# A fused transformer block: who reads k and r from a shared bank, and how attention B is divided in the last batches

**Trace summary.** The page is one execution under the profiler, slowest core; times in us unless marked ns, Lnnn a source line. Parts: engine busy times, 40 slices in busy tenths (PEclk is TensorE's granted clock), DMA queues, the critical chain, the costliest instruction groups (busy, mean ns, idle before and its releaser), DMA issues.

```text
span 1055.5 us, 21055 instructions
## 1 busy us (share of the span) xinstructions
PE 955.3 (91%) x8119; PEld 516.9 (49%) x8119; DVE 671.1 (64%) x1488; ACT 765.6 (73%) x879; POOL 422.4 (40%) x306
## 2 busy tenths in 40 slices
PE   5987889999999999999999999999999999798863
PEld 3775535455554545455454545455454545233222
DVE  5666537577675847577675857667675746856433
ACT  4555666878787787878787787878787787485850
POOL 3757252625343352625343352624443351403000
PEclk9999999999999999999999999999999999898985
DMA  5102222223131322223131322223131222232310
GB/s 169 29 12 91 61 69 83 80 75 107 52 114 47 91 74 79 90 71 110 54 112 48 83 78 82 91 71 111 48 103 51 71 81 81 70 91 75 95 41 15
DMA packets 67057, 80.62 MB, mean 76 GB/s; under 512 B 13313, under 2 KB 39810, under 8 KB 66946
## 3 DMA queue, kind: packets, MB, share of 16 engines
q1 hardware_dynamic: 66946, 79.15, 25.5%
HBM read 16.19 MB, written 20.97 MB: 35 GB/s over the span
## 4 chain that ended last, share of the span: by engine, by line
PE 68%; ACT 14%; DVE 9%; issue 3%; POOL 2%; SPq 1%; DMA 1%; ACTq 0%; DVEq 0%
PE PS L1457 18%; PE PS L1274 8%; PE PS L1413 7%; ACT work L599 6%; PE PS L1276 5%; PE PS L1275 5%; PE PS L1330 4%; PE PS L1381 3%; PE PS L1269 3%; PE PS L1374 3%; PE PS L1351 3%; PE PS L1368 2%; ACT hn L626 2%; PE PS L1430 2%; PE PS L1473 2%
## 5 line engine op out<-in xcount | busy, mean ns | idle before, releaser
L599 ACT ACTIVATE work<-PS 128x2048 f32<-128x2048 f32 x208 | 390.6, 1878 | 2.4 <-issue 0.6
L1457 PE MATMUL PS<-work,v 128*32 128x512 f32 x2048 | 278.2, 616 | 6.3 <-DVE U L974 5.2
L593 ACT ACTIVATE work<-PS 128x512 f32<-128x512 f32 x256 | 152.0, 597 | 163.2 <-PE PS L1276 161.0
L398 POOL TENSOR_TENSOR rs<-ve,half_neg 128x4 f32<-128x4 f32 x64 | 65.3, 1021 | 384.7 <-DVE ve L818 384.7
L411 POOL TENSOR_TENSOR work<-work,q_rcp 128x1024 f32<-128x1024 f32 x64 | 121.9, 1905 | 122.7 <-DVE q_rcp L870 122.7
L1274 PE MATMUL PS<-wqk,h1h 128*128 128x512 f32 x256 | 122.7, 479 | 25.7 <-ACT gate L640 13.4
L1413 PE MATMUL PS<-q_st,k_st 32*128 32x512 f32 x832 | 105.6, 496 | 1.8 <-ACT work L599 0.3
L1276 PE MATMUL PS<-wqk,h1l 128*128 128x512 f32 x256 | 102.3, 400 | 0.0
L1275 PE MATMUL PS<-wqk,h1h 128*128 128x512 f32 x256 | 102.2, 399 | 0.0
L867 DVE TENSOR_REDUCE q_sum<-work 128x16 f32<-128x1024 f32 x64 | 77.7, 1214 | 12.0 <-ACT work L593 11.8
L1330 PEld LDWEIGHTS PS<-work 128*64 128x64 f32 x2048 | 65.2, 138 | 41.0 <-ACT work L593 33.9
(11 more groups left out here) (144 smaller groups left out, 1589.3 us busy)
## 6 DMA issues: line engine op xcount, KB each, us to landing
qkv_scratch<-qkv_sb SPq DMA_DIRECT2D x16, 768.0 KB, 3.6
k_st<-k_hi SPq DMA_DIRECT2D x128, 64.0 KB, 2.1
k_st<-k_lo SPq DMA_DIRECT2D x128, 64.0 KB, 2.1
q_st<-q_hi SPq DMA_DIRECT2D x128, 64.0 KB, 2.1
q_st<-q_lo SPq DMA_DIRECT2D x128, 64.0 KB, 2.1
parted<-U SPq DMA_DIRECT2D x64, 128.0 KB, 2.8
xa<-in_attn_a_x SPq DMA_DIRECT2D x16, 256.0 KB, 2.9
xr<-in_attn_a_x SPq DMA_DIRECT2D x16, 256.0 KB, 3.1
```

The costliest lines, as they stand in the source:

```text
L398: pool.tensor_tensor(rs[:, :], ve[:, :], half_neg[:, :], ALU.pow).then_inc(rstd[n].sem, 1)
L593: act.activation((EQ, EK)[r // 2][c % 2][:, (r % 2) * 512:(r % 2) * 512 + 512], PS[:, bank, :], ACT.Exp)\
L599: act.activation(probs[n % 2], PS[:, 0:4, :], ACT.Exp).then_inc(z["s_exp"].sem, 1)
L1457: mm = pe.matmul(PS[32 * h:32 * h + 32, 6, :], v_flat[p][:, kc, at:at + 32], probs[n % 2][:, h, :], start=(n % 8 == 0), stop=(n % 8 == 7), ...
```

**Old kernel.**

| | before |
|---|---|
| time, median of 3 runs | 1057.42 us (1057.36 to 1058.03) |
| the profiled execution | 1057.29 us, span 1055.5 us |
| TensorE busy | 955.3 us, 91% |
| ScalarE busy | 765.6 us, 73% |
| VectorE busy | 671.1 us, 64% |
| GpSimd busy | 422.4 us, 40% |
| chain that ended last | TensorE 68%, ScalarE 14%, VectorE 9% |
| granted TensorE clock, mean | 0.972 of full speed |

**Task.**

```python
x = x + attn_a(layernorm(x))   # 16 heads of 64; softmax of q over its 64 channels, of k over the tokens;
                               # context = q^T k (64 x 64 per head), out = context applied to v, then w_out and b_out
x = x + ffn(layernorm(x))      # mixes each token with the one before it
x = x + attn_b(layernorm(x))   # 16 heads of 8, rotary embedding, ordinary softmax(q k^T / sqrt(8)) v, then W_O
x = x + ffn(layernorm(x))      # the same weights as the first ffn

def ffn(x):
    xr = mu_r * x + (1 - mu_r) * x_prev
    xk = mu_k * x + (1 - mu_k) * x_prev
    return sigmoid(xr @ W_r.T) * (square(relu(xk @ W_k.T)) @ W_v.T)
```

**Patch.**

- ReLU of k, in the pipeline, moves from ScalarE to VectorE. r is copied by VectorE from bank 4 to `r_sb`, and ScalarE computes the tanh of the gate from there. What TensorE waits for at bank 4 is the copy.
- The transposes and the k and r products of the FFNs are issued right after the scores of their sub-step, ahead of the weighing of values, and where a transpose or a context falls in the same sub-step it goes ahead of them. Context chunk 1 moves from sub-step 8 to 10.
- The second FFN's layer norm, in steps with attention A, is applied by GpSimd in two passes, where ScalarE had done it in four instructions.
- The last three batches of attention B (`LATE` on) are transposed to tokens, divided there and transposed back; the others still go by DMA and `parted`.
- Step 16 keeps four score tiles in one exponential; from step 17 on they are split in two as before.

The diff, without the declarations and the lines that only moved (`ffn_T`, `kq_T`, `ffn_k` and `ffn_r` stood between `context(a, 0)` and `ffn_v`):

```diff
@@ -210,15 +214,19 @@
         ("k_in0", 128), ("k_in1", 128), ("q_in0", 128), ("q_in1", 128),
-        ("s_mm", 16), ("s_exp", 16), ("pv", 16), ("pv_sb", 2), ("c_in", 64), ("c_rcp", 1), ("u_T", 2), ("u_norm", 4),
+        ("s_mm", 16), ("s_exp", 16), ("pv", 16), ("pv_sb", 2), ("u_T", 2), ("u_norm", 4),
         ("ct_ps", 1), ("ct_sb", 1), ("o_mm", 1), ("x2_in", 16), ("x3_ok", 1), ("out_st", 16))})
+att[0].update(c_in=sig("b_c_in", 64), c_rcp=sig("b_c_rcp"))
 sh_mm, sh_exp = sig("sh_mm", 16), sig("sh_exp", 16)
...
 FUSED = NB + 4
-SPLIT_FROM = NB - 3
+SPLIT_FROM = NB - 2
+LATE = NB - 3
@@ -230,7 +238,7 @@
         return Places(c1=8, T=2, M=3, Y=4, h1T=5, h3T=3, pb=4, hT1=8, k1=10, r1=11, kT=12, qT=13, v1=14, mid=5)
-    return Places(c1=8, T=2, M=3, Y=4, h1T=5, h3T=0, pb=3, hT1=7, k1=9, r1=10, kT=11, qT=12, v1=13, mid=5)
+    return Places(c1=10, T=2, M=3, Y=4, h1T=5, h3T=0, pb=3, hT1=7, k1=9, r1=10, kT=11, qT=12, v1=13, mid=5)
@@ -331,7 +339,7 @@
             stack_q(z, b, 1)
-        if there(e):
+        if there(e) and e < LATE:
             part_values(z, e, 1)
@@ -433,6 +442,16 @@
+    def ln3_apply(j):
+        _, mom, _, rs = stats[3]
+        hold(pool, ffn[1]["hT"], j - 1)
+        pool.tensor_tensor(hn2[:, :, :], x3[:, :, :], mom[:, 0, :].unsqueeze(2).to_broadcast([P, NC, D]),
+                           ALU.subtract).then_inc(sub3.sem, 1)
+        hold(pool, rstd[3], j)
+        hold(pool, sub3, j)
+        pool.tensor_tensor(hn2[:, :, :], hn2[:, :, :], rs[:, :].unsqueeze(2).to_broadcast([P, NC, D]),
+                           ALU.mult).then_inc(ln[3].sem, NC)
@@ -517,6 +536,8 @@
             rsqrt_var(3, e)
+        if E and not draining(i):
+            ln3_apply(e)
         if L:
@@ -640,12 +661,18 @@
+    def gates_copied(f, j, k):
+        hold(act, f["r_sb"], k)
+        act.activation(f["gate_sb"][:, :, :].rearrange("p c d -> p (c d)"), r_sb[:, :], ACT.Tanh, scale=0.5)\
+           .then_inc(f["gate"].sem, 1)
...
-    def cT_copy(z, j):
-        hold(act, z["ct_ps"], j)
+    def cT_copy(z, j, k):
+        hold(act, z["ct_ps"], k)
+        hold(act, z["o_mm"], j - 1)
         act.activation(cT[:, :], PS[:, 4, :], ACT.Copy).then_inc(z["ct_sb"].sem, 1)
@@ -725,10 +752,12 @@
                 exp_half(a, n, not B)
-            if B and A:
+            if B and b < SPLIT_FROM:
                 exp_scores(z, b, n)
-            if B and not A:
+            elif B:
                 exp_scores_split(z, b, n)
+            if n == 2 and E and e >= LATE:
+                cT_copy(z, e, e - LATE)
             if n == 2 and S:
@@ -744,22 +773,14 @@
                 scale_mu(f1, s)
-            if n == at.k1 and S:
-                hold(act, f2["act"], e - 1)
-                relu(f1, s)
-            if n == 8 and E and not draining(i):
-                ln_apply(3, e, x3, hn2)
             if n == 9 and E and not draining(i):
...
                 hold(act, f1["x"], s - 1, 1)
-                gates(f1, s)
-            if n == 11 and E:
-                hold(act, f1["act"], s)
-                relu(f2, e)
+                gates_copied(f1, s, s - 2)
             if n == 12 and E:
                 hold(act, f2["x"], e - 1, 1)
-                gates(f2, e)
+                gates_copied(f2, e, e)
@@ -904,6 +925,14 @@
+    def relu(f, j):
+        hold(dve, f["k"], j)
+        dve.tensor_scalar(k_relu[:, :], PS[:, 4, :], 0.0, None, ALU.max).then_inc(f["relu"].sem, 1)
+    def r_copy(f, j):
+        hold(dve, f["r"], j)
+        dve.tensor_copy(r_sb[:, :], PS[:, 4, :]).then_inc(f["r_sb"].sem, 1)
@@ -967,18 +996,20 @@
         hold(dve, z["pv"], b, 8 * u + 8)
-        if z is att[0]:
+        if z is att[1]:
+            hold(dve, z["u_T"], b, u - 1)
+        elif b <= LATE:
             hold(dve, z["c_in"], b - 1)
         else:
-            hold(dve, z["u_T"], b, u - 1)
+            hold(dve, z["u_T"], b - 1 - LATE)
         dve.tensor_copy(U[u][:, :], PS[:, 6, :]).then_inc(z["pv_sb"].sem, 1)
-    def normalise(z, b, u):
+    def normalise(z, k, u):
         src = PS[:, 7, :].rearrange("p (c h r) -> p c h r", c=NC, h=8)
-        hold(dve, z["u_T"], b, u + 1)
+        hold(dve, z["u_T"], k, u + 1)
         dve.reciprocal(den_rcp[:, :, :], src[:, :, :, 1]).then_inc(z["u_norm"].sem, 1)
-        hold(dve, z["u_norm"], b, 2 * u + 1)
+        hold(dve, z["u_norm"], k, 2 * u + 1)
         dve.tensor_tensor(c_tok[:, :, 64 * u:64 * u + 64].rearrange("p c (h d) -> p c h d", h=8),
@@ -1094,6 +1125,8 @@
             split_h3(l)
+        if E and e >= LATE:
+            normalise(z, e - LATE, 1)
         if L and draining(i):
@@ -1104,7 +1137,7 @@
             q_sums(a, 0)
-        if E:
+        if E and e < LATE:
             divide(z, e)
@@ -1122,14 +1155,14 @@
             ln_norm(1, s, x1, hn1)
+        if B and draining(i):
+            pv_copy(z, b, 0)
         if E and draining(i):
             ln_norm(3, e, x3, hn2)
-        elif E:
-            ln_shift(3, e)
         if A and not E:
...
             q_sums(a, 2)
-        if B:
+        if B and not draining(i):
             pv_copy(z, b, 0)
@@ -1139,9 +1172,15 @@
             rope_sum(z, l)
+        if S:
+            hold(dve, f2["act"], e - 1)
+            relu(f1, s)
         if A and E:
...
             q_sums(a, 2)
+        if S:
+            hold(dve, f2["gate"], e - 1)
+            r_copy(f1, s)
         if E and draining(i):
@@ -1151,7 +1190,15 @@
             split_kq(z, l, 0)
+        if E:
+            hold(dve, f1["act"], s if S else NB - 1)
+            relu(f2, e)
+        if L:
             split_kq(z, l, 1)
+        if E:
+            hold(dve, f1["gate"], s if S else NB - 1)
+            r_copy(f2, e)
+        if L:
             norm_maxima(l)
@@ -1165,6 +1212,8 @@
             add_gated(f2, e, x3, out_sb)
+        if B and b >= LATE:
+            normalise(z, b - LATE, 0)
         if at_batch(i, NB + 1):
@@ -1564,16 +1613,62 @@
                 if B and n == at.r1 + 1:
-                    hold(pe, f1["gate"], s)
+                    hold(pe, f1["r_sb"], s - 2)
                 if E and n == 12:
...
                 if E and n == 13:
-                    hold(pe, f2["gate"], e)
+                    hold(pe, f2["r_sb"], e)
                 proj_half(a, p, n, not B)
-            if B and A:
+            if B and b < SPLIT_FROM:
                 scores(z, b, n)
-            if B and not A:
+            elif B:
                 scores_split(z, b, n)
+            if n == 9 and E:
+                if S:
+                    hold(pe, f1["mix"], s)
+                elif L:
+                    hold(pe, p_ev, l)
+                else:
+                    hold(pe, z["u_norm"], e - LATE)
+                ffn_T(f2, 3, e)
+            if n == at.kT and L:
+                if E:
+                    hold(pe, f2["mix"], e)
+                else:
+                    hold(pe, f1["mix"], s)
+                kq_T(z, l, 0)
+            if n == at.qT and L:
+                hold(pe, z["split"], l, 2)
+                kq_T(z, l, 1)
+            if n == at.c1 and A:
+                hold(pe, ph_exp, a, 8)
+                context(a, 1)
+            if n == at.k1 and S:
+                if A and B:
+                    hold(pe, ph_exp, a, n + 1)
+                elif there(a + 1):
+                    hold(pe, h1_sb, a + 1)
+                else:
+                    hold(pe, ph_exp, NB - 1)
+                    hold(pe, f2["gate"], e - 1)
+                ffn_k(f1, s)
+            if n == at.r1 and S:
+                if A and B:
+                    hold(pe, ph_exp, a, n + 1)
+                ffn_r(f1, s)
+            if n == 11 and E:
+                if A:
+                    hold(pe, ph_exp, a, 12)
+                elif S:
+                    hold(pe, f1["gate"], s)
+                else:
+                    hold(pe, f2["gate"], e - 1)
+                ffn_k(f2, e)
+            if n == 12 and E:
+                if A:
+                    hold(pe, ph_exp, a, 13)
+                ffn_r(f2, e)
             if n == 1 and at_batch(i, 3):
@@ -1587,7 +1682,19 @@
                 hold(pe, f2["x"], e - 1, 1)
+                if E and e >= LATE:
+                    hold(pe, z["u_norm"], e - LATE, 2)
                 h3_transposes(l)
+            if n == 1 and E and e >= LATE:
+                if L:
+                    hold(pe, h3_sp, l)
+                else:
+                    hold(pe, f2["x"], e - 1, 1)
+                    hold(pe, z["u_norm"], e - LATE, 2)
+                u_transposes(z, e, 1)
+            if n == 2 and E and e >= LATE:
+                hold(pe, f2["gate"], e - 1)
+                c_transposes(z, e - LATE)
             if n == 2 and S:
@@ -1692,6 +1756,10 @@
                 context(a, 2)
+            if n == 15 and B and b >= LATE:
+                if E:
+                    hold(pe, f2["x"], e, 1)
+                u_transposes(z, b, 0)
```

(19 more changed lines are left out.)

**Forecast.** TensorE was taken to set the pace of the steady steps, waiting for bank 4 reads. Twelve steps at 1.9 us (23 us) plus 4 us at the end: 1057.4 - 23 - 4 = 1030 us, range 1013 to 1046.

**Outcome.** New time over old: 0.9963, so close to no change.

| | before | changed |
|---|---|---|
| time, median | 1057.2 us (9 runs) | 1053.45 us (9 runs, 1050.22 to 1055.27) |
| ratio to before | | 0.9963, 95% interval 0.9952 to 0.9974 |
| span of the profiled execution | 1055.5 us | 1053.5 us |
| ScalarE busy | 765.6 us | 735.6 us |
| VectorE busy | 671.1 us | 676.0 us |

The account below looks back on a forecast made before the run.

Parts of the forecast that it names:

- TensorE sets the pace of the steady steps: Steady steps: sub-steps come 3.24 us apart where nothing reads bank 4, but 4.22 us where k or r passes through it.
- ScalarE's reads at PSUM bank 4: Sub-steps with a k or r product: the next projection waits for ScalarE's read, 0.98 us, partly filled by transposes.
- 1.1 us a step: Steady steps, VectorE's queue: deduction for late reads, 0.3 us each behind k's and q's splits, about 0.5 behind the rope sum.
- The waits that the forecast named: VectorE: second relu behind k's split, second copy behind q's (0.3 us each), first relu behind rope sum (about 0.5 us).
- the strongest way to the slower side: GpSimd's two passes delay rope products, rope sum and first relu by 3 to 4 us; about 1066 us; chance of slower 0.05.
- A term that was not there: Sub-step 8: ScalarE is on the chain 1.45 us for the layer norm; GpSimd taking it over gains 0.6 us a step.
- 3.0 us a step before deductions: Steady steps: gain from moving the reads (2.4 us) and the layer norm (0.6 us), before 1.1 us for late reads.
- forecast as 2.4: Steady steps: gain in us a step if the read moves behind the weighing, 4 x 0.98 - 3 x 0.5.
- the forecast's net figure: Steady steps: 3.0 - 1.1 = 1.9 us gained a step, times twelve steps, 23 us.
- The drain: Last step and earlier draining steps: 4 us saved in all, less the added transposes on TensorE.
- the 3 to 4 us forecast: Last step: DMA 2.75 and reciprocal 3.36 us give way to three short stages of about 3 us, saving 3 to 4.
- the added transposes: Draining steps, TensorE: cost set against the saving that earlier draining steps repeat; no separate size given.

**Why the prediction was wrong.**

**What was right.** TensorE sets the pace of the steady steps, and ScalarE's reads at PSUM bank 4 cost it time: in nine steps it waited 16.3 us for them. Moving the product ahead of the weighing lets a read hide under the weighing's 1.0 us: with the reads in time, the sub-steps with a k or r product and a transpose took 3.77 to 3.80 us instead of 4.20 to 4.22.

**The step that failed.** The forecast took 1.1 us a step off its gain for reads that VectorE would make late, and that term was half of what came. TensorE's own work in sub-step 9 is 3.78 us (0.90 projection, 0.44 scores, 0.49 transposes, 0.96 product, 0.99 weighing, from start to start where nothing waits), and the sub-step took 5.19; sub-steps 11 and 12, of equal work, took 4.22 and 4.09. That is 1.41 + 0.44 + 0.31 = 2.2 us a step. The waits that the forecast named were right in kind and near in size: 0.3 each for the second relu and the second copy of r, behind the splits of k and q (0.45 and 0.29 us came back when they went ahead of the splits), and 0.5 for the first relu, behind a rope sum that waits for GpSimd (TensorE waited 0.51 us a step for it). What it put at nothing is the rest of sub-step 9, 0.9 us. The first FFN's mix, too, is in that queue, behind a copy of U that waits for TensorE's weighing in sub-step 8: VectorE stood idle for 5.4 us and then had to do five instructions in a row, and TensorE waited 0.51 us a step for the third of them, the second instruction of the mix. A wait of 0.21 us for ScalarE's exponential came with it, since sub-step 8 had become shorter than ScalarE's 2.48 us of exponentials (0.60 + 1.88).

**The main cause of the measured outcome** is therefore the order in VectorE's queue. TensorE's waits were exchanged, 16.3 us for 16.8 us in nine steps, not removed. With only five instructions of VectorE's queue put further ahead (the mix before the copy of U, first relu before the rope sum, second relu and second copy of r each before a split) the kernel took 1034.2 us instead of 1053.5 us: 0.9786 of the kernel before instead of 0.9963. The first two of these moves alone gave 1043.0 us. VectorE was only 64% busy throughout; what mattered was not its load but what stood at the head of its queue. The Trainium skill states this of the queues ("TensorE: Matmul & The Clock Gate", under "Architectural detail: the array is 16× 32×32, not 1× 128×128", the paragraph on queue depths: "ACT/DVE are strict FIFO"). The trace agrees: the mix's inputs were ready at 549.13 us, and it ran at 551.65 us, right behind the copy of U; k was ready at 554.61 us, and the relu started at 555.21 us, right behind the rope sum.

**GpSimd** was named as the strongest way to the slower side, with a price of 4 us a step, from two layer norm passes each longer than ScalarE's 1.45 us. They took about 1.04 us each. They did hold back the rope sum, and with it the first relu: that is the 0.51 us above. With the two passes moved behind the rope products the first relu was in time, but the transposes that need the layer norm then waited, 1.0 us each, and the kernel took 1055.0 us. GpSimd in its new place is dear only as long as the relu stands behind the rope sum: in the kernel of 1034.2 us it keeps the order of the change, and none of TensorE's waits in the nine steps is for it. What the change gives with the layer norm left on ScalarE was not tried.

**A term that was not there.** For taking the layer norm from ScalarE in sub-step 8, 0.6 us a step were counted because the chain went through it for 1.45 us. Sub-step 8 fell from 3.41 to 2.34 us, and 1.07 us of that is the context chunk that moved to sub-step 10. Nothing is left for the layer norm: the chain ran through ScalarE where TensorE was just as full. All of TensorE's waits in the kernel before come to 16.3 us in nine steps, 1.8 us a step, a sign that 3.0 us a step before deductions was too much.

So the sum per step was 3.0 - 1.1 = 1.9 us in the forecast, and is 2.2 + 0.1 - 2.2, near 0.1 us, in the profile (711.7 us for the twelve steps instead of 713.9). The 2.2 at its head, forecast as 2.4, is what the five sub-steps 8 to 12 would gain if they took their work alone; the 0.1 is from sub-step 0. That the kernel of 1034.2 us gained 1.9 us a step (57.70 us instead of 59.63), the forecast's net figure, is chance: it has none of the late reads for which the forecast had taken 1.1 us off.

**The drain** was forecast at 4 us saved. The division by tokens alone is worth about 8 us (with it taken out the kernel took 1062.0 us, 1.0037 of before): 4.4 us of it at the end, where the copy of U reached W_O in 3.9 us instead of 8.2, a little more than the 3 to 4 us forecast, and 2.7 to 3.0 us in step 17, the third last of the twenty, which the forecast had set against the added transposes. But the draining steps inherited the steady steps' order, which the forecast did not look at, and step 16, the first of them, took 3.5 to 9.4 us longer than before in the four profiles with this drain. There are no projections in the drain that wait for bank 4, VectorE does much of ScalarE's work as well, and TensorE stood 3.6 us for a mix with a weighing behind it in its queue. With ScalarE's reads and TensorE's old order in those steps alone, the kernel took 1047.7 us. By the ratios to the kernel before (0.9963 with the change, 0.9944 with the reads put back, 0.9908 with both), 3.8 of the 5.8 us gained are TensorE's order; the reads alone gave 1052.7 us, with an interval that overlaps the change's, so their share stays open. Step 16 was still 4 us longer than before with both put back, and the cause of that is open: what the one exponential over four tiles in step 16 is worth was not tried by itself.

**What to carry to other kernels.**

When work moves to an engine with idle time, don't ask whether it has room but what will stand ahead of the new instruction in its queue, and what each of those waits for; list the queue between the last instruction that ended in time and the new one. An instruction that waits long for another engine belongs behind those whose inputs are there already. A reorder made for the steady state should be looked at again in the fill and the drain, where the wait that it hides doesn't exist and the work that it delays may be what fills another.

**What the runs showed of the hardware.**

VectorE and GpSimd held each other up. In step 16 of the changed kernel, four tensor_scalar of 128x128 took 5.52 us in one place and 1.11 us in another (timeline of VectorE):

```profile
902.89 5.52 DVE L846 TENSOR_SCALAR hn<-x,mom,rs 128x128 f32<-128x128 f32 x4
...
912.91 1.11 DVE L846 TENSOR_SCALAR hn<-x,mom,rs 128x128 f32<-128x128 f32 x4
```

The four of 5.52 us lie beside three GpSimd instructions without a gap (timeline of GpSimd):

```profile
903.05 2.39 POOL L433 TENSOR_TENSOR mask_cos<-qkv_sb,cos_t 128x1024 f32<-128x1024 f32 x1 [0.84 <-DVE qkv_sb L926]
905.40 1.48 POOL L438 TENSOR_TENSOR rot<-qkv_sb,sin_t 128x512 f32<-128x512 f32 x1
906.84 1.48 POOL L439 TENSOR_TENSOR rot<-qkv_sb,sin_t 128x512 f32<-128x512 f32 x1
```

Taken one by one, the first of the four took 0.34 us, as all four do in the other place, and the next three 2.38, 1.52 and 1.52 us, and each of these ended 0.08 or 0.09 us after one of GpSimd's. In the three other profiles of kernels with this drain only one or two of the four were caught, and TensorE waited 3.1 to 3.6 us for them instead of 4.5; so part of what such a meeting costs is chance. The rope sum, with two inputs in SBUF, took 2.05 us beside two GpSimd instructions and 1.21 to 1.23 us where GpSimd did nothing. GpSimd was held up too: in the kernel with the mix and the first relu brought forward, its square of k (128x512) started beside a rope sum and took 2.02 us, where it takes 1.04 us elsewhere. The Trainium skill ("SBUF — State Buffer", "SBUF: two separate sides") tells of a port pair that the two share: "an exclusive lock, not a bandwidth split". The trace agrees as far as it goes: the three long ones did not run at one lower rate, each ended with a GpSimd instruction.

TensorE waited 4.50 us for the four, and its granted clock between 900 and 920 us was 0.67 of full speed. The weighing ahead of the wait took 1.06 us, the one behind it 1.94 us, at the lower of the two levels of its clock (1.2 instead of 2.4 GHz), so this wait cost more than its own length.
